# Split scores in fp32r, the mask row made at the start, epsilon kept in the norm statistics: one change to a four-block transformer kernel on Trainium2

**Profiler page.** The page is one execution under the profiler, slowest core; times in us unless marked ns, Lnnn a source line. Parts: engine busy times, 40 slices in busy tenths (PEclk is TensorE's granted clock), DMA queues, the critical chain, the costliest instruction groups (busy, mean ns, idle before and its releaser), DMA issues.

```text
span 390.2 us, 7529 instructions; the slowest of 8 cores (384.1 to 390.3 us)
## 1 busy us (share of the span) xinstructions
PE 363.6 (93%) x2664; PEld 307.7 (79%) x2664; DVE 238.2 (61%) x515; ACT 202.7 (52%) x689; POOL 166.3 (43%) x129
## 2 busy tenths in 40 slices
PE   7699999808999999999999999999999999989996
PEld 5578888708889997777889789878777886878796
DVE  6547875895755345777647654325637776577543
ACT  4736663306735354666468444442446665375342
POOL 1393283892082957257312464927111546200200
PEclk9989999966999999999999999999999999999999
DMA  7999983799159778964585159797111420000000
GB/s 206 312 278 260 297 262 122 247 322 344 47 208 325 231 251 233 315 219 133 179 262 173 54 165 328 238 290 250 54 63 58 152 75 35 15 0 3 1 2 27
DMA packets 20919, 68.61 MB, mean 176 GB/s; under 512 B 2834, under 2 KB 4754, under 8 KB 20882
## 3 DMA queue, kind: packets, MB, share of 16 engines
q1 hardware_dynamic: 12674, 41.40, 36.9%
q0 software_dynamic: 7056, 25.69, 19.7%
q10 hardware_dynamic: 1152, 1.05, 1.0%
HBM read 42.18 MB, written 0.26 MB: 109 GB/s over the span
## 4 chain that ended last, share of the span: by engine, by line
PE 84%; DVE 7%; issue 4%; ACT 2%; POOL 1%; DMA 1%; DVEq 0%; POOLq 0%; ACTq 0%
PE O_ps L332 9%; PE T L443 6%; PE A L278 5%; PE A L279 4%; PE A L285 4%; PE Q L278 4%; PE S L429 4%; PE Q L285 4%; PE Q L279 4%; PE S L551 4%; PE T L611 3%; DVE maskrow L1112 3%; PE M L429 2%; PE S L521 2%; PE S L637 2%
## 5 line engine op out<-in xcount | busy, mean ns | idle before, releaser
L1347 POOL TENSOR_TENSOR W<-stage,W 128x1024 fp32r<-128x1024 f32 x51 | 120.6, 2374 | 28.6 <-DMA W<-stage 28.0
L1332 POOL DMA_DIRECT2D W<-stage x49 | 27.8, 567 | 112.1 <-PE A L285 44.1
L954 ACT ACTIVATE S<-S,negmax 128x77 f32<-128x77 f32 x104 | 31.1, 302 | 25.5 <-DVE negmax L1194 23.1
L278 PE MATMUL Q<-hTh,W 128*128 128x256 f32 x128 | 35.9, 310 | 1.8 <-ACT hTh L797 1.8
L1315 POOL TENSOR_TENSOR rstd<-veps,halves 128x2 f32<-128x2 f32 x10 | 7.2, 725 | 60.3 <-DVE veps L1059 60.3
L851 ACT ACTIVATE S<-S,negmax 128x256 f32<-128x256 f32 x66 | 29.8, 453 | 5.8 <-DVE negmax L1132 5.8
L279 PE MATMUL Q<-hTh,W 128*128 128x256 f32 x128 | 32.3, 282 | 0.0
L551 PE MATMUL S<-kT,qkT 128*128 128x156 f32 x96 | 19.0, 323 | 13.3 <-DVE prob L1235 13.3
L774 ACT ACTIVATE probT<-T 128x512 f32<-128x512 f32 x24 | 14.4, 599 | 29.4 <-PE T L443 29.4
L774 ACT ACTIVATE oTh<-O_ps 128x256 fp32r<-128x256 f32 (+1 forms) x36 | 15.8, 439 | 23.3 <-PE O_ps L332 21.1
L443 PEld LDWEIGHTS T<-ident,prob 128*128 128x128 f32 x192 | 20.5, 140 | 9.2 <-DVE prob L1148 6.1
(11 more groups left out here) (219 smaller groups left out, 990.3 us busy)
## 6 DMA issues: line engine op xcount, KB each, us to landing
stage<-w_in SPq DMA_DIRECT2D x54, 512.0 KB, 6.2
W<-stage POOLq DMA_DIRECT2D x49, 512.0 KB, 6.5
W<-w_in SPq DMA_DIRECT2D x20, 384.0 KB, 10.4
W<-w_in SPq DMA_DIRECT2D x8, 512.0 KB, 9.0
bias<-bias_in ACTq DMA_DIRECT2D x7, 128.0 KB, 6.9
bias<-bias_in SPq DMA_DIRECT2D x2, 128.0 KB, 5.1
mln<-mln_in SPq DMA_DIRECT2D x2, 128.0 KB, 5.6
out<-X SPq DMA_DIRECT2D x2, 128.0 KB, 1.8
```

The source lines that it names most:

```text
L278: nc.tensor.matmul(o, lhs[0], rhs[0], start=(n in starts), stop=False, skip_group_check=True)
L954: e = nc.scalar.activation(scores, scores, ACT.Exp, bias=negmax[:, u, i:i + 1], accum_out=sums[:, u, i:i + 1])
L1332: pool.dma_start(high(i), staged(i)).then_inc(high_loaded[n % NSTAGE], 16)
L1347: nc.gpsimd.tensor_tensor(low(i), staged(i), high(i).bitcast(F32), ALU.subtract).then_inc(pool_split, 1)
```

**Old kernel.**

| what | value |
|---|---|
| median of 3 runs | 392.76 us (391.29 to 393.97) |
| the profiled execution's own time | 393.89 us |
| its span on the slowest core | 390.3 us (cores 384.1 to 390.3) |
| mean granted TensorE clock | 0.978 to 0.987 of full speed |
| busy: PE, DVE, ACT, POOL | 363.6, 238.2, 202.7, 166.3 us |
| granted clock, 78 to 88 us and 88 to 98 us of the span | 0.65 and 0.66 |
| PE's wait before its first product with V1 (L266), for POOL's low half | 2.62 us |
| four matmuls of 128x256 in fp32r (Q, L285), back to back | 0.47 us |
| the operation that adds epsilon (veps, L1059) | 0.17 us |
| a pair of 128x256 subtractions on DVE (hTl, L1042) | 0.76 us |
| POOL's wait before its first weight operation, to 16.42 us | 10.13 us |

**Computes.**

```python
def block(x, ctx):                                # L0, L1, L3
    x = attention(ln(x), ln(x)) + x               # self: 16 heads of 64, softmax over 256 keys
    x = attention(ln(x), ctx) + x                 # cross: 16 heads of 64, softmax over 77 keys
    a, gate = split(ln(x) @ w1 + b1)              # 2 x 1024
    return (a * gelu(gate)) @ w2 + b2 + x

def ln(x):
    return (x - mean(x)) * rsqrt(var(x) + 1e-5) * g + b

def masked(img, sent, mask):                      # L2: 8 heads of 256
    score = einsum(Q, K) / sqrt(256)
    score = where(mask != 0, score, -inf)
    out = concat(softmax(score) @ V) @ Wo + img
    return layernorm(out) * gamma + beta
```

**Change tried.** Six things change. (1) The mask row is made by DVE at the start, between its first two weight splits; the mask's integers come by a DMA on ACT's queue, issued after that of x. (2) In the self phases ACT writes q and k as fp32r high parts, DVE computes their low parts (`qk_low`), and the scores are three fp32r passes instead of one fp32 product; the high x high pass waits only for the high parts. (3) POOL's first two low parts no longer come after a DMA issue for a later chunk, and ACT splits chunk 3 before it copies V. (4) The statistics have a third group of three entries per row, count 0, mean 0 and 256 x epsilon, so that bn_aggr's variance holds epsilon; the separate addition and its semaphore are gone. (5) The products with the mask row run first and the masked scores are added to them. (6) The first gate and up products of a feed-forward phase are issued alternately.

```diff
-    bnst = sb("bnst", [P, JT, 6])
+    bnst = sb("bnst", [P, JT, 9])
...
         def scores(p):
-            pe.wait_ge(s["qk_copied"], PAIRS * r + p + 1)
+            pe.wait_ge(s["qk_high"], PAIRS * r + p + 1)
...
-            for j in range(JT):
-                for hh, i in enumerate(halves_):
-                    m = nc.tensor.matmul(headbank[(2 * p + hh) % 3][:, j * SEQ:(j + 1) * SEQ], qkT[i, u, j * P:(j + 1) * P],
-                                         qkT[i, u, SEQ:2 * SEQ], start=True, stop=True)
+            for n, (q, k) in enumerate(((qkh, qkh), (qkl, qkh), (qkh, qkl))):
+                if n == 1:
+                    pe.wait_ge(s["qk_split"], PAIRS * r + p + 1)
+                for j in range(JT):
+                    for hh, i in enumerate(halves_):
+                        m = nc.tensor.matmul(headbank[(2 * p + hh) % 3][:, j * SEQ:(j + 1) * SEQ],
+                                             q[i, u, j * P:(j + 1) * P], k[i, u, SEQ:2 * SEQ],
+                                             start=(n == 0 and j == 0), stop=(n == 2), skip_group_check=True)
...
             if i == 0:
-                low = product_early(pe, terms, 1, *hT_there(g), starts=(0, KT))
+                there = [[signal for signal in part for half in range(2)] for part in hT_there(g)]
+                low = product_early(pe, [terms[half * KT + k] for k in range(KT) for half in range(2)], 1, *there,
+                                    starts=(0, 1))
...
+        def mask(u):
+            if u == 0:
+                pe.wait_ge(mask_ready, 3)
+            if u == 2:
+                pe.wait_ge(fold_done, MPAIRS * 3 + 2)
+            for j in range(JT):
+                nc.tensor.matmul(scorebank[u][:, j * 2 * KEYP:(j + 1) * 2 * KEYP], ones[:, :],
+                                 maskrow[:, :, :].rearrange("p e c -> p (e c)"), start=(j == 0), stop=False,
+                                 skip_group_check=True)
+
+        for u in range(MPAIRS):
+            mask(u)
         scores(0)
...
-        def qk_copy(p):
+        def qk_high(p):
             act.wait_ge(s["qk_ready"], PAIRS * r + p + 1)
             after(act, s["s_ready"], PAIRS * r + p - 1)
-            nc.scalar.activation(qkT[:, p % 2, 0:SEQ], bankQ[:, 0:SEQ], ACT.Copy, scale=SCALE)
-            copy(qkT[:, p % 2, SEQ:512], bankQ[:, SEQ:512]).then_inc(s["qk_copied"], 1)
+            nc.scalar.activation(qkh[:, p % 2, 0:SEQ], bankQ[:, 0:SEQ], ACT.Copy, scale=SCALE)
+            copy(qkh[:, p % 2, SEQ:512], bankQ[:, SEQ:512]).then_inc(s["qk_high"], 1)
...
         if g == 0:
             act_split(act, BY_SCALAR[2])
+        if g == 0:
+            act_split(act, BY_SCALAR[3])
         v_copy(0)
         if g == 0:
-            act_split(act, BY_SCALAR[3])
             act_split(act, BY_SCALAR[4])
...
-            nc.vector.bn_stats(bnst[:, j, :], X[:, j, :]).then_inc(bn_ready, 1)
+            nc.vector.bn_stats(bnst[:, j, 0:6], X[:, j, :]).then_inc(bn_ready, 1)
...
-        nc.vector.tensor_scalar(veps[:, :], mv[:, :, 1], EPS, None, ALU.add).then_inc(ln_eps, 1)
...
+        def qk_low(p):
+            dve.wait_ge(s["qk_high"], PAIRS * r + p + 1)
+            nc.vector.scalar_tensor_tensor(qkl[:, p % 2, 0:SEQ], bankQ[:, 0:SEQ], SCALE, qkh[:, p % 2, 0:SEQ].bitcast(F32),
+                                           ALU.mult, ALU.subtract)
+            minus(qkl[:, p % 2, SEQ:512], bankQ[:, SEQ:512], qkh[:, p % 2, SEQ:512]).then_inc(s["qk_split"], 1)
+
+        qk_low(0)
         if g == 0:
             dve_split(dve, BY_VECTOR[2])
         v_copy(1)
         maxima(0)
         maxima(1)
+        qk_low(1)
         normalise(0)
...
             if p + 1 < PAIRS:
                 normalise(2 * p + 2)
+            if p + 2 < PAIRS:
+                qk_low(p + 2)
...
-        if g == 0:
-            dve_mask(dve)
...
-            for later in (chunks[n:n + 3] if n == 0 else chunks[n + 2:n + 3]):
-                if later not in BY_SCALAR:
+            if i not in BY_SCALAR:
+                for later in (chunks[n:n + 3] if n == 0 else chunks[n + 2:n + 3]):
                     high_load(later)
...
             nc.gpsimd.tensor_tensor(low(i), staged(i), high(i).bitcast(F32), ALU.subtract).then_inc(pool_split, 1)
+            if i in BY_SCALAR:
+                high_load(chunks[n + 2])
...
             act.dma_start(X[:, 1, :], x_tiles[:, 1, :]).then_inc(x_loaded[1], 16)
+            act.dma_start(maskint[:, :], mask_in).then_inc(mask_loaded, 16)
...
+            nc.vector.memset(bnst[:, :, 6:8], 0.0).then_inc(eps_made, 1)
+            nc.vector.memset(bnst[:, :, 8:9], DM * EPS).then_inc(eps_made, 1)
+            dve.wait_ge(eps_made, 2)
...
             dve_split(dve, BY_VECTOR[0])
+            dve_mask(dve)
             dve_split(dve, BY_VECTOR[1])
```

More of the change, by code:

```diff
@@ L118, in build @@
     halves = sb("halves", [P, JT])
-    bnst = sb("bnst", [P, JT, 6])
+    bnst = sb("bnst", [P, JT, 9])
     mv = sb("mv", [P, JT, 2])
-    veps = sb("veps", [P, JT])
     rstd = sb("rstd", [P, JT])
@@ L170, in build @@
     x_loaded = [sem("x_loaded0"), sem("x_loaded1")]
-    ln_loaded, ctx_loaded, consts_loaded, mln_loaded = [
-        sem(n) for n in ("ln_loaded", "ctx_loaded", "consts_loaded", "mln_loaded")]
+    ln_loaded, ctx_loaded, ffb_loaded, mask_loaded, mln_loaded = [
+        sem(n) for n in ("ln_loaded", "ctx_loaded", "ffb_loaded", "mask_loaded", "mln_loaded")]
     consts_made, mask_ready, warm_made = sem("consts_made"), sem("mask_ready"), sem("warm_made")
-    keys_zeroed = sem("keys_zeroed")
+    keys_zeroed, eps_made = sem("keys_zeroed"), sem("eps_made")
     stage_loaded = [sem(f"stage_loaded{i}") for i in range(NSTAGE)]
@@ L183, in build @@
     x_done, xb_done = sem("x_done"), sem("xb_done")
-    bn_ready, ln_stats, ln_eps, rstd_ready = sem("bn_ready"), sem("ln_stats"), sem("ln_eps"), sem("rstd_ready")
+    bn_ready, ln_stats, rstd_ready = sem("bn_ready"), sem("ln_stats"), sem("rstd_ready")
     xhat_centred, xhat_by_act = sem("xhat_centred"), sem("xhat_by_act")
@@ L190, in build @@
     for kind, names in {
-        "self": "qk_ready qk_copied v_ready v_by_act v_by_dve s_ready max_ready exp_done sum_inv p_norm "
+        "self": "qk_ready qk_high qk_split v_ready v_by_act v_by_dve s_ready max_ready exp_done sum_inv p_norm "
                 "pT_ready pT_by_act pT_by_dve o_ready o_high o_split o_step",
@@ L356, in qk @@
             if p > 0:
-                pe.wait_ge(s["qk_copied"], PAIRS * r + p)
+                pe.wait_ge(s["qk_split"], PAIRS * r + p)
             if p == 0:
@@ L681, in up @@
             if i == 0:
-                low = product_early(pe, terms, 1, *hT_there(g), starts=(0, KT))
+                there = [[signal for signal in part for half in range(2)] for part in hT_there(g)]
+                low = product_early(pe, [terms[half * KT + k] for k in range(KT) for half in range(2)], 1, *there,
+                                    starts=(0, 1))
+                low[-2].then_inc(s["g_ready"], 1)
             else:
                 low = product_early(pe, terms[:KT], 1, (), ()) + product_early(pe, terms[KT:], 1, (), ())
-            low[KT - 1].then_inc(s["g_ready"], 1)
+                low[KT - 1].then_inc(s["g_ready"], 1)
             low[-1].then_inc(s["a_ready"], 1)
@@ L717, in scores @@
                 pe.wait_ge(fold_done, MPAIRS * 2)
-                pe.wait_ge(mask_ready, 3)
-            if u >= 2:
-                pe.wait_ge(fold_done, MPAIRS * 3 + 2)
             for j in range(JT):
@@ L726, in scores @@
                         pe.wait_ge((xT_by_act, xT_by_dve)[k], 1)
[L727 to L732, removed]
+                    m = nc.tensor.matmul(o, xT[:, k, j * P:(j + 1) * P],
+                                         mkT[:, 4 * u + 2 * k:4 * u + 2 * k + 2, :].rearrange("p i c -> p (i c)"),
+                                         start=False, stop=(k == KT - 1), skip_group_check=True)
             m.then_inc(s["s_ready"], 1)
@@ L859, in pT_copy @@
             copy(probT[:, h % 2, :], bankT[h % 2][:, :]).then_inc(s["pT_by_act"], 1)
-        qk_copy(0)
+        qk_high(0)
         if g == 0:
             act_split(act, BY_SCALAR[2])
+        if g == 0:
+            act_split(act, BY_SCALAR[3])
         v_copy(0)
         if g == 0:
-            act_split(act, BY_SCALAR[3])
             act_split(act, BY_SCALAR[4])
         exps(0)
-        qk_copy(1)
+        qk_high(1)
         exps(1)
@@ L876, in act_self @@
             if p + 2 < PAIRS:
-                qk_copy(p + 2)
+                qk_high(p + 2)
             if p + 1 < PAIRS:
@@ L1002, in act_ff @@
         if r == 0:
-            act.wait_ge(consts_loaded, 32)
+            act.wait_ge(ffb_loaded, 16)
         def gelu(i):
@@ L1105, in dve_mask @@
     def dve_mask(dve):
-        dve.wait_ge(consts_loaded, 32)
+        dve.wait_ge(mask_loaded, 16)
+        dve.wait_ge(consts_made, 2)
         for e in range(2):
@@ L1313, in pool_rsqrt @@
     def pool_rsqrt(pool, g):
-        hold(pool, ln_eps, g + 1)
```

(6 more changed lines are left out.)

**Estimate beforehand.** TensorE, busy for 93% of the span, was taken to set the time. Savings of 14.7 + 2.5 + 5 + 1.5 + 0.8 = 24.5 us were to turn 392.8 into 368.3 us, range 363.5 to 374.

**After the run.** The kernel now needs 3.1% less time.

| what | before | after |
|---|---|---|
| median of four executions | 393.37 us | 380.89 us |
| the profiled execution's own time | 393.89 us | 381.08 us |
| its span on the slowest core | 390.3 us | 379.3 us |

The ratio is 0.969, with a 95% interval of 0.962 to 0.975: about 12 us less. 24.5 us had been forecast, and 380.9 us lies above the range of 363.5 to 374 us.

A forecast was written before the change was run, and what follows sets the result against it.

The forecast's parts named there:

- The step that the mask's 12.68 us are waiting and not work: First cross phase: VectorE's mask row waits for GpSimd, ending at 86.25 where GpSimd first pauses; moved, it costs under 1 us.
- The step from that wait to the gain: First cross phase, 47.5 us, falls to the second's 32.8 us for the same work, returning 14.7 us.
- The start: At the start TensorE waits 2.62 us for GpSimd's low half of V1; without the earlier DMA, about 2.5 us return.
- The scores: Self phases: three fp32r passes take 0.7 us against 1.06; with VectorE's added work, 0.2 us a pair saved, 5 us.
- Epsilon: Ten norms: epsilon from the statistics takes one operation of about 0.2 us from each, 1.5 us.
- The masked phase: Mask products run ahead of the masked scores, where folds keep TensorE busy; with the reordered gate product, 0.8 us.
- The way to a slower time: VectorE's late subtractions hold bankQ, pair period 6 instead of 5.2 us, 24 pairs lose 19 us: 395 us; slower 0.02.

**Why the forecast went the right way and was twice too large.**

The forecast was 368.3 us (363.5 to 374), 24.5 us less than before; measured were 380.9 us, about 12 us less (ratio 0.969, 0.962 to 0.975).

**The main cause of the gain and of the miss.** About half of the gain comes from VectorE's mask row, an operation of 0.2 us that stood still for 12.68 us behind GpSimd's subtractions while TensorE waited 12.1 us. With GpSimd held until the row was made, the operation took 0.23 us in its old place, and the kernel took 386.1 to 387.4 us. With the mask row moved and nothing else changed, the kernel took 386.4 us beside a median of 392.2, so 5.8 us came back where 14.7 were forecast. The rest of the gain is 1.0 us in each of the two later self phases, 1.6 us in the masked phase, and what the first self phase kept.

The miss comes from what followed the mask row. On the slowest core of the changed kernel TensorE was ready for the norm before the first feed-forward phase at 100.1 us, on that of the kernel before at 116.3 us. But the DMA engines were full (a share of 1.11 from 88 to 98 us), and the weights arrived no sooner there: GpSimd's sixth subtraction of the phase began at 86.88 us before and at 89.88 us after. The norm's power of -0.5 is done by GpSimd, in order, behind subtractions that waited for those copies. On that core this cost a wait of 6.0 us and then matmuls at half clock: the granted clock was 0.50 from 106 to 110 us, and the feed-forward phase took 27.8 instead of 24.7 us. With two subtractions and their copies moved behind that norm and two more behind the next, the same kernel took 373.2 us in one execution, with spans of 366 to 367 us on six cores.

**The step that the mask's 12.68 us are waiting and not work: right.** Besides the run with GpSimd held, three values over the cores say so: 6.93, 9.81 and 12.68 us lie 2.88 us apart, which is the time from one subtraction of GpSimd to the next. The reason given, that the row is released at GpSimd's first pause, was wrong. On the core that was read it ended at 86.25 us, in GpSimd's issue from 86.09 to 86.67 us, and the pause came behind that issue; on every other core too it ended in an issue between two subtractions. Why it misses one, two or three such gaps is not settled. The Trainium skill, SBUF — State Buffer, section "SBUF: two separate sides", says that VectorE and GpSimd share a pair of SBUF ports as an exclusive lock, held for a whole instruction, which a VectorE operation needs when it runs in a two-port mode. The traces agree in kind; the wait measured here was longer than one instruction of GpSimd, 12.68 against 2.35 us.

**The step from that wait to the gain, "the first cross phase becomes as long as the second": wrong.** It compared 47.5 with 32.8 us for the same work of TensorE, but not the same work beside it: GpSimd does nine subtractions in the first cross phase and four in the second, and in the kernel before the DMA share was 0.89 and 1.04 from 78 to 88 and from 88 to 98 us, against 0.52 over the second cross phase. The wait had been time in which the weight stream caught up: from 98 to 108 us the share was 0.06. The first cross phase took 40.7 us instead of 32.8, and the feed-forward phase lost 3.2 us more: 11.1 us of the miss. With the subtractions behind the norms the first cross phase does take 32.3 us on six cores, so the size was that of the stage after its next wait had been removed too.

**The start: right for its own stage, not for the total.** 2.5 us were forecast for the earlier low half of V1. TensorE waited 2.1 to 3.4 us for it over the cores before and at most 0.5 us after. The first self phase got 3.6 us shorter on the slowest core (4.4 us in the mean of eight), 0.9 us of which is that of the scores in the other self phases; other parts act at the start too and were not separated. Most of this was paid back on the slowest cores. With only the mask row moved, the first cross phase began at 70.2 us and the first feed-forward phase ended at 135.0; in the changed kernel these were 65.3 and 133.9. By that point the change had gained 7 us (140.9 to 133.9), where 17.2 were forecast for mask and start together.

**The scores: right in kind, 2.3 us too large.** 0.2 us a pair were forecast, 5 us in all; with the fp32 product put back the self phases grew by 0.90 us for eight pairs, so the passes save 0.11 us a pair, 2.7 us in all. The step that failed took 1.06 us for the fp32 product and 0.7 us for the six steps of three passes. The first number is the time until the next operation starts. The second counts six equal steps of 0.12 us, but in the trace the first and the last step took 0.22 and 0.21 us (starts at 50.88, 51.10 and 51.58, the next operation at 51.79). Taken alike, the chains of the two kernels show 0.91 against 1.06 us: 0.15 us was there to be had. VectorE's two added operations fit into its wait, as forecast: its wait before the reciprocal was 1.01 us before and 0.16 us after.

**Epsilon: 1.5 us forecast, about a tenth of a us a norm measured.** From bn_aggr to the scaling of x a quiet norm took 140.46 - 138.92 = 1.54 us before and 133.28 - 131.85 = 1.43 us after: the operation of 0.17 us went, but the power took 0.79 instead of 0.72 us and bn_aggr slightly longer. The second feed-forward phase, where the reordered gate product acts too, did not change at all (22.95 us).

**The masked phase: 0.8 us forecast with the gate product, 1.6 us measured** (27.35 to 25.76 us). The phase got shorter, as forecast. That the products with the mask row left the path of the scores was the reason given; how the 1.6 us divide between them and the rest was not tested.

**The way to a slower time**, VectorE holding the bank of q and k until it sets the period, did not come about: a pair of heads took 5.07 us instead of 5.22.

**What to carry to other kernels.**

A long wait on the critical path is also time in which the streams beside it catch up. Before its whole length is counted as gain, ask what will be due that much sooner, from which queue, and behind what; the nearest twin stage is a fair measure only if the DMA and the helping engines do the same there. An operation that everything waits for, such as the power in a norm, should not stand in an in-order queue behind work that waits for a DMA: moving four subtractions behind two norms with their copies was worth 6 to 8 us here (380.9 to 373.2 us; by the ratios to the kernel before, 0.969 and 0.953, it is 6).

When a tiny operation shows a huge duration, compare it over the cores: durations that differ by whole periods of another engine name that engine.

**What the runs showed of the hardware.**

- A one-source VectorE operation from SBUF to SBUF waits while GpSimd works through its subtractions, and can miss up to three of the gaps between them: 1x156 elements took 0.23, 6.93, 9.81 or 12.68 us, and an operation of 0.35 us took 2.28 us at 98.36.
- After a short wait of TensorE the clock can be halved too: on cores 1 and 2 of the changed kernel a wait of 0.7 us before the transposes at 65 us was followed by a granted clock of 0.50 from 66 to 70 us, and the other six, without that wait, had 1.00. The length of the wait alone does not decide it: with the fp32 scores put back, waits of 0.6 and 0.7 us at the same place on cores 2 and 5 were followed by 1.00, and so was a wait of 2.9 us at the start on core 7 of the kernel before. What decides it no run here separates. The Trainium skill, TensorE: Matmul & The Clock Gate, Part 1, says that the array's clock is halved when activity is low and that activity releases it; the half clock behind the 6.0 us wait agrees with that.
- Two fp32r matmuls of 64x256 on the two halves of the array start together, one such pair every 0.12 us between the first and the last (51.22, 51.34, 51.46 in the timeline of the kernel after); three passes cost 0.91 us where fp32 costs 1.06 us.
